# Three of seven first-layer chunks of a recommendation tower in high and low fp32r parts

### Which function is being tuned?

```python
def _cin_layer(X0, Xi, W, b):
    H = W.shape[0]
    F0_, Fi = (X0.shape[1], Xi.shape[1])
    Wr = W.reshape(H, F0_, Fi)
    return jnp.einsum('hjk,bjd,bkd->bhd', Wr, X0, Xi) + b[None, :, None]
...
Xi = X0                      # (512, 39, 16); every layer gives 128 maps
for W, b in Ws:
    Xi = _cin_layer(X0, Xi, W, b)
    res.append(Xi.sum(axis=2))
...
h = jnp.concatenate([z, dense_ctx], axis=1)       # 384 + 16
h = jnp.maximum(h @ W_top1 + b_top1, 0.0)         # 512
h = jnp.maximum(h @ W_top2 + b_top2, 0.0)         # 256
y = h @ W_top3
```

### Which lines change?

Chunks 2, 4 and 6 are no longer one single-precision matmul. ScalarE rounds the chunk's products to fp32r (`p_hi`), GpSimd subtracts this from them (`p_lo`), and TensorE runs three fp32r passes: high weights on high, low weights on high, high weights on low. The weights' parts are made once at the start. The parts of the products have two buffers each, used in turn, so chunk 6 waits until chunk 2 has been contracted. The copies stand at slots 1.5, 5 and 12 (`s`), the subtractions at 2.6, 7 and 12.7 (`t`), the matmuls as before at 10.6, 19.8 and 29. The first group of rows, done ahead of the first body, keeps the seven single-precision matmuls. `h1`, which the tail uses, moves onto memory of `xb`, which makes room.

```diff
--- before.py
+++ after.py
@@ -36,6 +36,9 @@
 PP = NF * NSH
 XROWS = 2 * NF - 20
 XBASE = [17 - NSH * c for c in range(NCH - 1)] + [0]
+
+SPLIT = (2, 4, 6)
+NSP = len(SPLIT)
 SHIFTS = [[19 - base - r for r in range(NSH)] for base in XBASE]
 
 
@@ -61,9 +64,10 @@
 O_ACT = 1.3
 MIDDLE = dict(m=[1.4 + 4.6 * c for c in range(NCH)], x1=(29.6, 30.6), o=[21, 30, 40, 50], e=24.5,
               n=[4.5, 14.5, 24.5, 34.5], g=[3 + 1.5 * i for i in range(QF)], p=[20 + 2.2 * c for c in range(NCH)],
-              q=[], r=[12.5, 22.5, 32.5, 42.5], kinds=KINDS)
+              q=[], r=[12.5, 22.5, 32.5, 42.5], s=[1.5, 5, 12], t=[2.6, 7, 12.7], kinds=KINDS)
 FIRST = dict(MIDDLE, m=[9 + 3.2 * c for c in range(NCH)], q=[0.1 * c for c in range(NCH)],
-             g=[13, 15, 17, 19, 23, 25, 27, 29, 33, 34], p=[35 + 0.5 * c for c in range(NCH)])
+             g=[13, 15, 17, 19, 23, 25, 27, 29, 33, 34], p=[35 + 0.5 * c for c in range(NCH)],
+             s=[6, 10.5, 17], t=[10.3, 12.7, 18.5])
 LAST = dict(MIDDLE, o=[21, 30, 38, 50], kinds=KINDS_LAST)
 
 
@@ -88,11 +92,12 @@
     steps = [(t * NS + k, (at["kinds"][t][k], t, k)) for t in range(TG) for k in range(NS)
              if at["kinds"][t][k] != "D"]
     steps += [(at["e"] + 0.5, ("E", 0, 0)), (at["x1"][0], ("X", 0, 0))]
+    steps += [(x, ("S", i, 0)) for i, x in enumerate(at["s"])]
     return steps + [(s + O_ACT, ("O", t, 0)) for t, s in enumerate(at["o"])]
 
 
 def pool_order(at):
-    return [(x, (kind.upper(), i, 0)) for kind in "gpqr" for i, x in enumerate(at[kind])]
+    return [(x, (kind.upper(), i, 0)) for kind in "gpqrt" for i, x in enumerate(at[kind])]
 
 
 def in_bodies(order):
@@ -178,6 +183,11 @@
     return count(g, SCALED, len(kinds) - kinds.count("D"))
 
 
+def turn(par, i):
+
+    return (NSP * par + i) % 2
+
+
 def count(g, per_group, within):
 
     return g * per_group + within
@@ -204,6 +214,8 @@
         w_hi = sb("w_hi", [P, NF * H], F32R)
         w_lo = sb("w_lo", [P, NF * H], F32R)
         w0s = sb("w0s", [P, NCH, H])
+        w0_hi = sb("w0_hi", [P, NSP, H], F32R)
+        w0_lo = sb("w0_lo", [P, NSP, H], F32R)
 
         outer = sb("outer", [P, NJ, B])
         outer_flat = outer[:, :, :].rearrange("p j b -> p (j b)")
@@ -230,7 +242,7 @@
         z0 = sb("z0", [P, B])
         bias = sb("bias", [P, 16])
         b1r = sb("b1r", [P, H])
-        h1 = sb("h1", [P, 4, B])
+        parts = sb("parts", [P, 4, GC], F32R)
 
         y = [pb(f"y{i}")[:, :] for i in range(YB)]
         ps_x1 = pb("ps_x1")
@@ -250,6 +262,10 @@
         s_embt = [sem("s_embt0"), sem("s_embt1")]
         s_prod = sem("s_prod")
         s_prod_first = sem("s_prod_first")
+        s_w0hi = sem("s_w0hi")
+        s_w0lo = sem("s_w0lo")
+        s_phi = sem("s_phi")
+        s_plo = sem("s_plo")
         s_l0 = sem("s_l0")
         s_x1hi = sem("s_x1hi")
         s_x1 = sem("s_x1")
@@ -303,7 +319,10 @@
         o_hi = [w_hi[:, i * B:(i + 1) * B] for i in range(8)]
         o_lo = [w_lo[:, i * B:(i + 1) * B] for i in range(8)]
         x_sum0, x_sum2 = z0[:, :], x2[:, :, :].rearrange("p t h -> p (t h)")
-        h1_sb = [h1[:, m, :] for m in range(4)]
+
+        p_hi, p_lo = [parts[0:PP, i, :] for i in (0, 1)], [parts[0:PP, i, :] for i in (2, 3)]
+
+        h1_sb = [w2_raw[:, m * B:(m + 1) * B] for m in range(4)]
         h2_sb = [xa[:, m, :] for m in range(2)]
 
 
@@ -466,6 +485,17 @@
                     if c == 0:
 
                         pe.wait_ge(s_x1, count(g, 2, 0))
+                if c in SPLIT and not (isinstance(g, int) and g == 0):
+                    i = SPLIT.index(c)
+                    if isinstance(g, int) and g == 1:
+                        pe.wait_ge(s_w0lo, 1)
+                    hi, lo = p_hi[turn(par, i)], p_lo[turn(par, i)]
+                    pe.wait_ge(s_plo, count(g, NSP, i + 1 - NSP))
+                    nc.tensor.matmul(ps_x1[:, :], w0_hi[0:PP, i, :], hi, start=False, stop=False)
+                    nc.tensor.matmul(ps_x1[:, :], w0_lo[0:PP, i, :], hi, start=False, stop=False)
+                    nc.tensor.matmul(ps_x1[:, :], w0_hi[0:PP, i, :], lo, start=False,
+                                     stop=(c == NCH - 1)).then_inc(s_l0, 1)
+                    return
                 nc.tensor.matmul(ps_x1[:, :], w0s[0:PP, c, :], xb[0:PP, par, c, :], start=(c == 0),
                                  stop=(c == NCH - 1)).then_inc(s_l0, 1)
 
@@ -605,6 +635,16 @@
                 nc.scalar.activation(x1_hi[:, par, :], ps_x1[:, :], ACT.Identity, bias=b0_c,
                                      scale=1.0).then_inc(s_x1hi, 1)
 
+            def product_high(g, par, i):
+                c = SPLIT[i]
+                act.wait_ge(s_prod, count(g, NCH, c + 1 - NCH))
+
+                if i >= 2:
+                    act.wait_ge(s_l0, count(g, NCH, SPLIT[i - 2] + 1))
+                elif not (isinstance(g, int) and g == 1):
+                    act.wait_ge(s_l0, count(g, NCH, SPLIT[i - 2 + NSP] + 1 - NCH))
+                nc.scalar.copy(p_hi[turn(par, i)], xb[0:PP, par, c, :]).then_inc(s_phi, 1)
+
             def outer_out(g, t, ps):
                 n = count(g, TG, t)
                 act.wait_ge(s_outer, n + 1)
@@ -634,6 +674,8 @@
                         fields_out(g + 1, 1 - par, bank(g, ("E", 0, 0)))
                     elif kind == "X" and there(g + 1):
                         x1_out(g + 1, 1 - par)
+                    elif kind == "S" and there(g + 1):
+                        product_high(g + 1, 1 - par, a)
                     elif kind == "O" and there(g if own else g - 1):
                         outer_out(g if own else g - 1, a, bank(g, ("O", a, 0), own))
 
@@ -644,6 +686,10 @@
             for k in range(NS):
                 c = slice(k * 512, k * 512 + len(fields_of(k)) * H)
                 nc.scalar.copy(w_hi[:, c], w1_raw[:, c]).then_inc(s_w1hi, 1)
+            act.wait_ge(s_w0sum, 1)
+            for i, c in enumerate(SPLIT):
+                last = nc.scalar.copy(w0_hi[:, i, :], w0s[:, c, :])
+            last.then_inc(s_w0hi, 1)
             fields_out(0, 0, y[YB - 1])
             x1_out(0, 0)
             body(0, 0)
@@ -753,6 +799,10 @@
                 dve.wait_ge(s_ab[0][c], 32 if c == 0 else 16)
                 product(nc.vector, 0, c).then_inc(s_prod_first, 1)
             x1_low(0, 0)
+            dve.wait_ge(s_w0hi, 1)
+            for i, c in enumerate(SPLIT):
+                last = nc.vector.tensor_tensor(w0_lo[:, i, :], w0s[:, c, :], w0_hi[:, i, :].bitcast(F32), ALU.subtract)
+            last.then_inc(s_w0lo, 1)
             body(0, 0)
             body(1, 1)
             with dve.Fori(0, 5) as pair:
@@ -795,6 +845,12 @@
                 pool.wait_ge(s_ab[par][c], loads(g, par, 32 if c == 0 else 16))
                 product(nc.gpsimd, par, c).then_inc(s_prod, 1)
 
+            def product_low(g, par, i):
+
+                pool.wait_ge(s_phi, count(g, NSP, i + 1 - NSP))
+                nc.gpsimd.tensor_tensor(p_lo[turn(par, i)], xb[0:PP, par, SPLIT[i], :],
+                                        p_hi[turn(par, i)].bitcast(F32), ALU.subtract).then_inc(s_plo, 1)
+
             def sum_up(g, t):
 
                 n = count(g, TG, t)
@@ -819,6 +875,8 @@
                         pairs(g + 2, par, i)
                     elif kind == "Q":
                         pairs(g + 1, 1 - par, i)
+                    elif kind == "T" and there(g + 1):
+                        product_low(g + 1, 1 - par, i)
                     elif kind == "R" and there(g if own else g - 1):
                         sum_up(g if own else g - 1, i)
 
```

### Where does the old version spend its time?

One profiled execution on the slowest core, in us unless ns is written; L12 is line 12 of the kernel. 1 busy time (PEld: TensorE's weight loads), 2 busy tenths in 40 slices (PEclk: granted clock), 3 DMA queues, 4 the chain that ended last, 5 costly groups with the idle time before them and its releaser, 6 DMA issues.

```text
span 664.1 us, 11748 instructions
## 1 busy us (share of the span) xinstructions
PE 633.3 (95%) x2502; PEld 457.1 (69%) x2502; DVE 547.1 (82%) x1357; ACT 483.7 (73%) x1695; POOL 404.6 (61%) x490
## 2 busy tenths in 40 slices
PE   0589999999999999999999999999999999999998
PEld 0257767777777777777777777777777777766563
DVE  2468888988898989898989889888989898888741
ACT  0347868787878778787878787877778787986742
POOL 5778877776858494858576776858492531122420
PEclk9999999999999999999999999999999999999999
DMA  7464242314140404031221314140404000600000
GB/s 214 110 168 103 59 117 46 93 15 125 14 124 9 127 7 128 7 100 36 66 71 42 95 18 119 14 123 9 129 7 130 2 5 0 239 5 1 0 1 0
DMA packets 66834, 44.52 MB, mean 67 GB/s; under 512 B 47457, under 2 KB 50401, under 8 KB 66546
## 3 DMA queue, kind: packets, MB, share of 16 engines
q1 hardware_dynamic: 61682, 42.85, 22.3%
q0 software_dynamic: 5120, 1.32, 2.9%
HBM read 40.89 MB, written 1.94 MB: 64 GB/s over the span
## 4 chain that ended last, share of the span: by engine, by line
PE 84%; POOL 7%; DVE 3%; issue 3%; DMA 2%; SPq 1%; ACT 0%; DVEq 0%; POOLq 0%
PE y L482 20%; PE y L483 19%; PE y L484 19%; PE ps_x L469 12%; PE y L490 5%; POOL rows L789 4%; POOL xb L684 2%; PE y L558 2%; PE y L537 2%; DVE acc L718 2%; DVE acc L727 1%; PE y L579 1%; PE y L569 1%; PE y L567 1%; PE y L568 1%
## 5 line engine op out<-in xcount | busy, mean ns | idle before, releaser
L625 ACT ACTIVATE y<-y,embs 128x128 f32<-128x128 f32 x1286 | 351.7, 354 | 69.8 <-PE y L484 68.2
L482 PE MATMUL y<-w_hi,x_hi 128*128 128x512 f32 (+1 forms) x640 | 301.6, 471 | 2.7 <-issue 1.6
L718 DVE SCALAR_TENSOR_TENSOR acc<-y,embs,acc 128x128 f32<-128x128 f32 x954 | 270.2, 345 | 15.8 <-PE y L484 0.5
L727 DVE TENSOR_TENSOR acc<-y,acc 128x512 f32<-128x512 f32 x322 | 222.0, 690 | 48.2 <-ACT y L625 32.8
L483 PE MATMUL y<-w_lo,x_hi 128*128 128x512 f32 (+1 forms) x640 | 247.6, 387 | 0.0
L484 PE MATMUL y<-w_hi,x_lo 128*128 128x512 f32 (+1 forms) x640 | 246.5, 385 | 0.0
L789 POOL DMA_INDIRECT rows<-in_table,idx x160 | 153.6, 960 | 55.7 <-issue 40.4
L482 PEld LDWEIGHTS y<-w_hi,x_hi 128*128 128x128 f32 x640 | 120.2, 188 | 56.0 <-issue 11.8
L483 PEld LDWEIGHTS y<-w_lo,x_hi 128*128 128x128 f32 x640 | 120.5, 188 | 44.0 <-issue 21.9
L803 POOL TENSOR_TENSOR halves<-acc 128x256 f32<-128x256 f32 x64 | 47.2, 737 | 148.8 <-DVE acc L718 135.8
L484 PEld LDWEIGHTS y<-w_hi,x_lo 128*128 128x128 f32 x640 | 120.2, 188 | 24.0
(11 more groups left out here) (59 smaller groups left out, 219.9 us busy)
## 6 DMA issues: line engine op xcount, KB each, us to landing
xb<-xt SPq DMA_DIRECT2D x112, 234.0 KB
xa<-xt SPq DMA_DIRECT2D x16, 234.0 KB
rows<-in_table,idx POOLq DMA_INDIRECT x160, 2.5
outer<-in_w SPq DMA_DIRECT2D x1, 2496.0 KB, 13.4
xb<-in_w SPq DMA_DIRECT2D x1, 2496.0 KB, 10.5
embd<-embs SPq DMA_DIRECT2D x128, 10.0 KB
xt<-rows SPq DMA_DIRECT2D x80, 20.0 KB, 1.6
emb_t<-xt SPq DMA_DIRECT2D x16, 78.0 KB
```

Source lines behind the costliest of these rows:

```text
L482: nc.tensor.matmul(o[:, 0:n], hi, w_hi[:, c], start=True, stop=False)
L625: last = nc.scalar.mul(to[:, c], ps[:, c], embs[:, par, t, f:f + 1])
L718: nc.vector.scalar_tensor_tensor(out=a[:, c], in0=ps[:, c], scalar=embs[:, par, t, f:f + 1], in1=a[:, c], op0=ALU.mult, op1=ALU.add).then_ ...
L727: nc.vector.tensor_tensor(a[:, 0:n], ps[:, 0:n], a[:, 0:n], ALU.add).then_inc(s_chain, 1)
```

### How long did it take before?

| what | value |
|---|---|
| time, median of three runs | 666.6 us (666.16 to 669.62) |
| profiled execution, its own time | 666.01 us |
| its span in the profile | 664.1 us |
| TensorE matmuls busy | 633.3 us (95%) |
| VectorE busy | 547.1 us (82%) |
| ScalarE busy | 483.7 us (73%) |
| GpSimd busy | 404.6 us (61%) |
| share of TensorE in the chain that ended last | 84% |

### What happened to the run time?

Slower: a run takes 1.6% more time than it did.

The changed kernel takes 678.17 us (median of four runs, 676.94 to 678.58) against 667.21 us of the kernel before in the same comparison: a ratio of 1.0156, with a 95% interval of 1.0124 to 1.0188. It is slower by 1.6%, where a gain of 1.3% was forecast.

A forecast was written before the change was run, and what follows sets the result against it. The prediction took TensorE to bound the kernel: 666.6 us, less 9.2 us for 45 split chunks, plus 0.3 us for splitting the weights, gave 657.7 us, with a range of 655 to 663 us.

The forecast's parts named there:

- TensorE sets the time, so its saving is the kernel's saving: Mid-run, TensorE is busy for all of a 100 us stretch; shortening its instruction stream shortens the time if others keep up.
- GpSimd rises to 81% and so is harmless: Per body, three subtractions of 1.29 us take GpSimd from about 24 to 28 us (81%), not passing TensorE.
- 0.3 us into its sum for splitting the weights: At the start, splitting the weights adds about 0.5 us at most; the sum counts 0.3 us.
- A split chunk saves 0.20 us: First layer: three passes take 0.68 us instead of 0.88 us; 45 split chunks save 9.2 us.
- 35.3 us, by counting tiles: Body length before, from 34 tiles of four per body in 300 us; 34.7 us was expected after.
- Casts on ScalarE can be absorbed: Per body, three copies of at most 0.71 us raise ScalarE to 87%; seven banks of lead absorb a 0.7 us delay.
- The strongest way to the other side: Copies of 0.71 us delay scalings and hold banks TensorE needs; all 45 on the path give 689 us; slower: chance 0.06.

### Why was the prediction wrong?

- **TensorE sets the time, so its saving is the kernel's saving.** This held for the kernel before and stopped holding with the change. The main cause of the slowdown is the 45 subtractions of 1.29 us on GpSimd. With them cut to 16 of 512 columns, and everything else as changed, the kernel took 665.99 us and not 678.17. With the single-precision matmuls put back and the casts and subtractions kept, it took 677.77 us; twelve later bodies got 1.8 us longer by it, where 5.5 us had been saved, so two thirds of the saving had gone into waiting.
- **GpSimd rises to 81% and so is harmless.** This is the step that failed. The share came out as forecast (80.5% from 250 to 350 us), but it is an average. GpSimd works in the order of its queue, and its spare time lies in front of one tile sum of each body. The other sums stand behind gathers, products and now subtractions. In the body looked at, two of four end 0.05 us before the outer products that wait for them. That the place in the queue decides, and not only the amount of work, is read from these rows; the same subtractions in another place were not tried. The busy share also leaves out that gathers start 1.25 us apart though each shows 0.95 us: 0.30 us of gap on each of ten per body. From 250 to 550 us its wait for VectorE, the real slack, fell from 69.9 to 31.9 us.
- **The start was not looked at.** The forecast put 0.3 us into its sum for splitting the weights and nothing for the first bodies, where GpSimd makes an extra set of products. The weights cost nothing that is seen (TensorE's first transposes came 0.7 us earlier). The first two intervals between transposes grew by 6.7 us, with two TensorE holes of 2.4 and 2.5 us and a stretch at the 1.2 GHz level behind each. Leaving groups 1 and 2 unsplit brought 678.2 down to 669.8 us.
- **A split chunk saves 0.20 us.** The direction was right. In the changed kernel the three passes take 0.71 us (308.21 to 308.92 in the trace), 0.24 each and not 0.227, while a single-precision chunk with fifteen passes behind it still takes 4.28 us to the next one, so such a chunk is still 0.88 us. Freed of the subtractions a steady body went from 35.60 us before the change to 35.14, 0.15 us for each of three chunks: 6.9 us over 45, not 9.2 (the forecast's own 0.20 us would make 9.1). The forecast also had the body of the kernel before at 35.3 us, by counting tiles; from one set of transposes to the next it is 35.60. The Trainium skill ("FP8 and Floating Point Precision", TensorE Precision Notes) has true FP32 as four passes through the array. The trace agrees roughly, 0.88 us being 3.9 fp32r passes of 0.227 us.
- **Casts on ScalarE can be absorbed.** Right in the steady bodies: small casts left the time at 677.86 us. Wrong in the first body, where the cast waited 3.9 us for a product with the scalings behind it. Moving that cast back by some slots took the time from 678.2 to 677.2 us: TensorE's hole of 2.4 us went and one of 1.35 us came, where it waited for the subtraction instead, and 1.9 us went to a low clock earlier in the profiled execution. What the move alone is worth stays open.
- **The strongest way to the other side was named as ScalarE and VectorE delaying banks, 689 us.** The time did come out on that side, but by another engine: with the casts made small and the subtractions kept, it stayed at 677.86 us.
- **The 3.5 us lost at the end are most likely not the change's.** The part from the dense layers on took 58.86 us and not 55.38. In it stands a stretch of low clock (granted 0.68 from 620 to 630 us), which the profiled execution of the kernel before did not have. All traces of variants of the changed kernel have it, but one execution with groups 1 and 2 unsplit had a mean clock of 1.000, so not every execution does. Those of the kernel before spread with the clock: in 19 runs beside the experiments their spans went from 663.2 us at a mean clock of 1.000 to 668.2 us at 0.992, and their median time was 668.5 us. Against that median the change costs 9.7 us. The stretch also stayed with small subtractions. Where the clock was low in the executions of the kernel before that were not profiled was not seen, and what starts it was not found.

### What carries over to other kernels?

Before giving an engine more work, look not at its busy share but at where its idle time lies, and which of its results stand behind the new instruction in its queue: GpSimd, busy for 68% of the span, had no spare time in front of two of its four sums. What was not tried here follows from that: the same subtractions right behind the sums, or on VectorE. Price the first bodies by their own rows. Here GpSimd's queue was fullest in them, and the holes of 2.4 and 2.5 us on TensorE had a stretch of halved clock behind them, though not in every execution. A cheaper form on the bound engine is worth its saving only as far as making its operands is cheaper still: here 0.15 us of TensorE saved per chunk was bought with 1.29 us of GpSimd and 0.69 us of ScalarE.

### What did the runs show of the hardware?

- The same product of 117x512 single-precision numbers takes 1296 ns on GpSimd and 693 ns on VectorE. The lines from the trace of the changed kernel, ns as least, median and most:

```profile
L730 POOL TENSOR_TENSOR xb<-xb,xa x105: 1252/1296/1326, 44.3 to 544.6; 117x512 f32<-117x512 f32 x105
L730 DVE TENSOR_TENSOR xb<-xb,xa x7: 692/693/757, 29.5 to 35.3; 117x512 f32<-117x512 f32 x7
```

  The Trainium skill ("GPSIMD Engine Reference", Engine selection) puts GpSimd at about twice VectorE's time for elementwise work on two inputs; the trace agrees with 1.87 times. Here VectorE was itself at 89%, and moving the subtractions to it was not tried.
- The mean granted clock of one and the same kernel, on one chip, went from 1.000 to 0.992 from run to run, and with it the span by 5.0 us, or 0.75%. One profiled execution can be at either end of that.
- A hole on TensorE was followed by a low clock in some executions and not in others. The same hole in the first body, 2.36 us in the changed kernel and 2.35 us with the single-precision matmuls put back, had a granted clock of 0.83 in the ten microseconds from 50 us in the one and 1.00 in the other.
